# Seams: the second norm works on out * rstd + x, and GpSimd adds the first norm's shift to what is stored

### What does this kernel compute?

```python
def _layernorm(x, axis=-1, eps=1e-05):
    m = jnp.mean(x, axis=axis, keepdims=True)
    v = jnp.var(x, axis=axis, keepdims=True)
    return (x - m) / jnp.sqrt(v + eps)

...
    x = x + _layernorm(_L1_attn_ref(_layernorm(x, axis=-1), ...), axis=-1)
    x = x + _layernorm(_L1_ffn_ref(_layernorm(x, axis=-1), ...), axis=-1)
```

### Which lines change?

`y = out * rstd + x` takes the place of `(out - mean) * rstd` and of the addition behind it: one VectorE instruction makes y, and the second norm works on y, which differs from the new x by one number per token only, so that its normalised value is the same. GpSimd adds that number (the shift, -mean * rstd) to y and writes the new x over the old one, to be stored. A block's y and its statistics for the second norm are taken in the block's own step; `xn` comes one step later, `xh` two and `xl` three steps later. The loads of x now wait for the store that frees their buffer.

```diff
     def gpsimd(self, pool, b):
         r = b % self.RING
-        pool.wait_ge(self.x_loaded[r], 16 * (b // self.RING + 1))
-        pool.wait_ge(self.normed, b + 1)
-        pool.tensor_tensor(self.x_new[:, r, :], self.x_new[:, r, :], self.x_in[:, r, :], ALU.add).then_inc(self.x_ready, 1)
+        pool.wait_ge(self.y_ready, b + 1)
+        pool.wait_ge(self.shifted[0], b + 1)
+        pool.tensor_tensor(self.x[:, r, :], self.y[:, r, :], self.shift[0][:, b:b + 1].to_broadcast([P, D]),
+                           ALU.add).then_inc(self.x_ready, 1)
...
     def load(self, sp, b):
+        r = b % self.RING
         if b >= self.RING:
-            sp.wait_ge(self.x_ready, b - self.RING + 1)
+            sp.wait_ge(self.stored[r], 16 * (b // self.RING))
...
     def scalar(self, act, s):
...
         if s < TB:
             self.root(act, 0, s)
-        if not last and 0 <= s - 1 < TB:
-            self.root(act, 1, s - 1)
...
             act.wait_ge(self.turned, b + 1)
             act.activation(self.turned_to[0][:, :, b * P:(b + 1) * P], ...
                            ACT.Copy).then_inc(self.hi, 1)
+        if s < TB:
+            self.root(act, 1, s)
...
     def vector(self, dve, s):
         if s < TB:
             self.ready(dve, s)
             self.statistics(dve, 0, s, self.out(s))
         if not last and 0 <= s - 1 < TB:
-            dve.wait_ge(self.x_ready, s)
-            self.statistics(dve, 1, s - 1, self.x_new[:, (s - 1) % self.RING, :])
-        if s < TB:
-            dve.wait_ge(self.rooted[0], s + 1)
-            dve.reciprocal(...).then_inc(self.inverted[0], 1)
...
-            dve.tensor_scalar(self.x_new[:, s % self.RING, :], self.out(s), self.mv[0][:, s, 0:1], self.rstd[0][:, s:s + 1],
-                              ALU.subtract, ALU.mult).then_inc(self.normed, 1)
-        if last:
-            return
-        if 0 <= s - 1 < TB:
             self.inverse(dve, 1, s - 1)
-        b = s - 2
-        if 0 <= b < TB:
+            self.shift_of(dve, 1, s - 1)
+        b = s - 3
+        if not last and 0 <= b < TB:
             dve.wait_ge(self.hi, b + 1)
             cols = slice(b * P, (b + 1) * P)
             dve.tensor_tensor(self.turned_to[1][:, :, cols], ...
+        if s < TB:
+            r = s % self.RING
+            self.inverse(dve, 0, s)
+            dve.wait_ge(self.x_loaded[r], 16 * (s // self.RING + 1))
...
+            dve.wait_ge(self.inverted[0], s + 1)
+            dve.scalar_tensor_tensor(self.y[:, r, :], self.out(s), self.rstd[0][:, s:s + 1], self.x[:, r, :],
+                                     ALU.mult, ALU.add).then_inc(self.y_ready, 1)
+            self.shift_of(dve, 0, s)
+            if not last:
+                dve.wait_ge(self.y_ready, s + 1)
+                self.statistics(dve, 1, s, self.y[:, r, :])
...
                     if b >= 2:
-                        pe.wait_ge(way.normed, b - 1)
+                        pe.wait_ge(way.y_ready, b - 1)
```

More of the change, by code:

```diff
@@ L248 @@
     RING = 4
+    STEPS = TB + 3
     def __init__(self, core, name, consts, x_src, x_dst, out, ready, tiles, turned_to=None, turn_banks=None):
@@ L254, in __init__ @@
         self.out, self.ready, self.turn_banks, self.turned_to = out, ready, turn_banks, turned_to
-        self.x_in, self.x_new, self.xn, self.small = tiles
+        self.x, self.y, self.xn, self.small = tiles
         small = lambda n, i: self.small[:, n * TB * 6 + i * TB:n * TB * 6 + (i + 1) * TB]
@@ L269, in __init__ @@
         self.shifted = [sem(f"shifted{i}") for i in range(2)]
-        self.normed, self.x_ready, self.xn_ready = sem("normed"), sem("x_ready"), sem("xn_ready")
+        self.y_ready, self.x_ready, self.xn_ready = sem("y_ready"), sem("x_ready"), sem("xn_ready")
         self.turned, self.hi, self.lo = sem("turned"), sem("hi"), sem("lo")
@@ L276, in tiles @@
     def tiles(sb):
-        return (sb("x_in", [P, Seam.RING, D])[:, :, :], sb("x_new", [P, Seam.RING, D])[:, :, :],
+        return (sb("x", [P, Seam.RING, D])[:, :, :], sb("y", [P, Seam.RING, D])[:, :, :],
                 sb("xn", [P, 2, D])[:, :, :], sb("small", [P, Seam.SMALL])[:, :])
     def load(self, sp, b):
+        r = b % self.RING
         if b >= self.RING:
-            sp.wait_ge(self.x_ready, b - self.RING + 1)
-        sp.dma_start(self.x_in[:, b % self.RING, :], self.src[b]).then_inc(self.x_loaded[b % self.RING], 16)
+            sp.wait_ge(self.stored[r], 16 * (b // self.RING))
+        sp.dma_start(self.x[:, r, :], self.src[b]).then_inc(self.x_loaded[r], 16)
     def sync(self, sp):
         for b in range(TB):
-            if b + self.RING < TB:
-                self.load(sp, b + self.RING)
             sp.wait_ge(self.x_ready, b + 1)
-            sp.dma_start(self.dst[b], self.x_new[:, b % self.RING, :]).then_inc(self.stored[b % self.RING], 16)
+            sp.dma_start(self.dst[b], self.x[:, b % self.RING, :]).then_inc(self.stored[b % self.RING], 16)
+            if b and b - 1 + self.RING < TB:
+                self.load(sp, b - 1 + self.RING)
         for i in range(self.RING):
@@ L317, in scalar @@
                 act.wait_ge(self.turned, b - 1)
-            act.activation(self.xn[:, b % 2, :], self.x_new[:, b % self.RING, :], ACT.Identity, scale=self.rstd[1][:, b:b + 1],
+            act.activation(self.xn[:, b % 2, :], self.y[:, b % self.RING, :], ACT.Identity, scale=self.rstd[1][:, b:b + 1],
                            bias=self.shift[1][:, b:b + 1]).then_inc(self.xn_ready, 1)
@@ L333, in inverse, with shift_of @@
         dve.reciprocal(self.rstd[i][:, b:b + 1], self.std[i][:, b:b + 1]).then_inc(self.inverted[i], 1)
+    def shift_of(self, dve, i, b):
         dve.wait_ge(self.inverted[i], b + 1)
@@ L365, in vector @@
                               self.turned_to[0][:, :, cols].bitcast(F32), ALU.subtract).then_inc(self.lo, 1)
+        if s < TB:
+            r = s % self.RING
+            self.inverse(dve, 0, s)
+            dve.wait_ge(self.x_loaded[r], 16 * (s // self.RING + 1))
+            if s >= self.RING:
+                dve.wait_ge(self.x_ready, s - self.RING + 1)
+                if not last:
+                    dve.wait_ge(self.xn_ready, s - self.RING + 1)
+            dve.wait_ge(self.inverted[0], s + 1)
+            dve.scalar_tensor_tensor(self.y[:, r, :], self.out(s), self.rstd[0][:, s:s + 1], self.x[:, r, :],
+                                     ALU.mult, ALU.add).then_inc(self.y_ready, 1)
+            self.shift_of(dve, 0, s)
+            if not last:
+                dve.wait_ge(self.y_ready, s + 1)
+                self.statistics(dve, 1, s, self.y[:, r, :])
     def tensor(self, pe, b):
@@ L1654, in _ @@
                 act.activation(sel_gu[0:GU_GROUPS, :, :].rearrange("g s n -> g (s n)"), scale_gu, ACT.Copy).then_inc(scale_hi, 1)
-                for s in range(TB + 2):
+                for s in range(Seam.STEPS):
                     way.scalar(act, s)
```

### Where does the old version spend its time?

How to read it: one execution, slowest core, us unless ns; L and a number is a source line. 1 busy time by engine, 2 the same in 40 slices (tenths; PEclk the granted TensorE clock), 3 DMA queues, 4 the chain that set the end, 5 groups by cost and what they waited for, 6 DMA issues and landing times. The chain is left out here.

```text
span 1927.2 us, 28065 instructions
## 1 busy us (share of the span) xinstructions
PE 1703.8 (88%) x8922; PEld 1326.4 (69%) x8922; DVE 1060.8 (55%) x2304; ACT 794.7 (41%) x1756; POOL 639.7 (33%) x622
## 2 busy tenths in 40 slices
PE   4979999857999928999999999999999999999675
PEld 3845555544777716877887877878778778878553
DVE  4477777374555463645545645555555455555644
ACT  3137777632222232533533444444445335334331
POOL 3023222333332232532532543433334425323401
PEclk9979999987999959999999999999999999999878
DMA  3621211122112021000000010000000000000212
GB/s 111 147 46 40 37 19 19 31 71 59 45 33 72 0 65 39 23 6 28 22 5 28 22 33 0 27 27 5 22 27 22 5 27 22 16 0 12 81 41 87
DMA packets 69897, 68.63 MB, mean 36 GB/s; under 512 B 10549, under 2 KB 47047, under 8 KB 69818
## 3 DMA queue, kind: packets, MB, share of 16 engines
q1 hardware_dynamic: 69832, 67.82, 13.2%
HBM read 53.75 MB, written 13.63 MB: 35 GB/s over the span
## 5 line engine op out<-in xcount | busy, mean ns | idle before, releaser
L1169 POOL TENSOR_TENSOR a_probs<-a_probs,a_rinv 128x128 f32<-128x128 f32 (+7 forms) x256 | 285.7, 1148 | 629.2 <-DVE a_rinv L1360 629.2
L1378 DVE TENSOR_TENSOR a_pt_l<-bank,a_pt_h 128x256 fp32r<-128x256 f32 (+1 forms) x448 | 222.5, 499 | 405.5 <-ACT a_pt_h L1281 401.4
L1281 ACT ACTIVATE a_pt_h<-bank 128x256 fp32r<-128x256 f32 (+1 forms) x448 | 199.3, 445 | 566.6 <-PE bank L1519 566.1
L1323 DVE CUSTOM_DVE_ANT_0 a_probs<-slot,mask 128x1024 f32<-128x1024 f32 (+7 forms) x256 | 192.9, 754 | 66.6 <-PE slot L379 59.8
L828 DVE CUSTOM_DVE_ANT_0 a_junk<-slot,mask 128x128 f32<-128x128 f32 (+7 forms) x256 | 181.2, 752 | 58.3 <-PE slot L850 56.7
L1519 PE MATMUL bank<-ident,a_probs 128*128 128x128 f32 x1152 | 202.3, 276 | 6.6 <-POOL a_probs L1169 5.4
L1243 ACT ACTIVATE a_probs<-a_probs,a_low 128x1024 f32<-128x1024 f32 (+7 forms) x256 | 197.5, 774 | 23.7 <-DVE a_low L1323 22.8
L379 PE MATMUL bank<-a_pt_h,a_vh 128*128 128x256 f32 (+1 forms) x448 | 178.1, 398 | 15.6 <-DVE a_vl L1316 15.6
L812 ACT ACTIVATE a_pt<-bank 128x512 f32<-128x512 f32 (+3 forms) x384 | 161.1, 498 | 56.1 <-PE bank L877 53.7
L379 PE MATMUL slot<-a_kh,a_qh 128*128 128x512 f32 (+3 forms) x384 | 138.1, 360 | 37.4 <-DVE a_ql L1316 14.1
L1519 PEld LDWEIGHTS bank<-ident,a_probs 128*128 128x128 f32 x1152 | 143.6, 141 | 36.6 <-POOL a_probs L1169 6.2
(11 more groups left out here) (286 smaller groups left out, 3618.1 us busy)
## 6 DMA issues: line engine op xcount, KB each, us to landing
wq_raw<-in_L_attn_w_q SPq DMA_DIRECT2D x32, 256.0 KB, 6.1
a_wo_raw<-in_L_attn_w_o SPq DMA_DIRECT2D x32, 256.0 KB
f_raw<-in_L_ffn_qweight_gu SPq DMA_DIRECT2D x80, 64.0 KB, 2.3
s_x_in<-x_after SPq DMA_DIRECT2D x4, 1024.0 KB, 5.6
a_q_stack<-q_parts SPq DMA_DIRECT2D x30, 128.0 KB
f_raw<-in_L_ffn_qweight_down SPq DMA_DIRECT2D x10, 256.0 KB, 3.3
q_first<-q_parts SPq DMA_DIRECT2D x18, 128.0 KB, 4.7
acc<-in_L_attn_resid SPq DMA_DIRECT2D x2, 1024.0 KB, 5.4
```

Of the source, the lines that this page charges most:

```text
L1169: pool.tensor_tensor(block_of(u, b), block_of(u, b), rinv[:, u % NB, b:b + 1].to_broadcast([P, width(u, b)]), ALU.mult).then_inc(norm_done, 1)
L1281: act.activation(pt_h[:, n % 4, c:HALF], tbank[n % 2][:, c:HALF], ACT.Copy).then_inc(pt_hi, 1)
L1323: dve.tensor_tensor_reduce(block_of(u, b), slot_of(n)[:, 0:w], mask[:, T - w:T], 1.0, 3e38, ALU.add, ALU.min, low[:, i, b:b + 1]).then_inc ...
L1378: dve.tensor_tensor(pt_l[:, n % 4, c:HALF], tbank[n % 2][:, c:HALF], pt_h[:, n % 4, c:HALF].bitcast(F32), ALU.subtract).then_inc(pt_lo, 1)
```

### How fast was the old version?

| what | value |
|---|---|
| median of 3 runs | 1930.35 us (1928.24 to 1930.61) |
| the profiled execution | 1928.96 us, span 1927.2 us |
| busy: PE, DVE, ACT, POOL | 1703.8, 1060.8, 794.7, 639.7 us |
| first seam: first statistics to the end of the last `xl` | 399.28 to 442.24 us |
| second seam, the same | 676.14 to 717.06 us |
| 399.50 to 442.00 us: PE, DVE, ACT, POOL busy; granted clock | 27.05, 27.58, 17.77, 10.16 us; 0.82 |
| 676.00 to 718.00 us: the same | 11.45, 27.90, 15.20, 10.13 us; 0.59 |

### What was expected?

Both seams were taken to be bound by VectorE's order of instructions; savings of 10.5 and 7 us, together 17, less 1 to 3 us TensorE may give back, with 1914 us predicted, between 1909 and 1920.

### What happened to the run time?

Faster: a run takes 0.88% less time than it did.

| | before | after |
|---|---|---|
| median | 1930.48 us (6 runs, 1928.24 to 1931.92) | 1913.38 us (6 runs, 1912.63 to 1914.16) |
| ratio to before | | 0.9912, 95% interval 0.9899 to 0.9925 |
| the profiled execution, its span | 1928.96 us, 1927.2 us | 1912.63 us, 1910.9 us |
| first seam, first statistics to the end of the last `xl` | 42.96 us | 34.33 us (399.89 to 434.22) |
| second seam, the same | 40.92 us | 34.54 us (668.58 to 703.12) |

A forecast was written before the change was run, and what follows sets the result against it.

The forecast's parts named there:

- VectorE's wait before `xl`: Both seams: VectorE stands still 1.36 us a step before `xl`; putting `xl` a step later makes that wait go.
- The steps: Estimated 3.6 us a step in the first seam, 3.6 plus an addition of 0.7 in the second's later steps.
- The seams: First seam 32.5 us instead of 42.96, second 34 instead of 40.92: 10.5 and 7 us, together 17.
- TensorE's amount of work: First seam: products, turn and hot tiles need 3.2 to 3.8 us a step, which may give back 1 to 3 us.
- blocks no longer wait for GpSimd's addition: In the seams, no block waits for GpSimd's 1.26 us any more.
- about as much work: VectorE in the seams: y reads two operands, like the `xl` row of 0.69 us, in place of a normalisation.
- the root of the first norm hides: In the seams, the first norm's root has the shift and `xl` of earlier blocks to hide behind.
- The way to slower: GpSimd's add holds VectorE up 1.26 us in all 16 steps: 20 us against 17 saved, 1933 us; slower had chance 0.02.

### Why was the prediction right?

- **The main cause.** VectorE's wait before `xl`, 1.36 us or a little more for every block but the last, was named as what goes: 10.3 and 10.2 us of it in the two seams before, 1.4 and 1.4 us after, 17.7 us less. Moving `xl` one step later in the kernel before, and nothing else, took 1911.35 us; putting it back in the changed kernel took 1931.28 us, the time of before. The two seams together took 83.9 us before, 68.9 after the change, 69.0 with `xl` alone moved and 87.2 with it alone put back. The gain is that one index; the new formula and the rest of the new order added nothing to it that shows.
- **The steps.** Estimated 3.6 us in the first seam and 4.3 us in the second with its addition; measured 3.57 and 4.27 us. The whole was forecast at 1914 us and came to 1913.38. That it came so near is in part luck: the 15.0 us by which the seams are shorter, taken from the median of before, make 1915.5 us.
- **The seams.** The second was counted at 34 us and took 34.54. The first was counted at 32.5 us, with 1 to 3 us to be given back by TensorE; it took 34.33, and the wait for TensorE is 1.8 us. The prediction gave TensorE's amount of work as the reason, 3.2 to 3.8 us a step, but the wait lies in steps 2 and 3 alone, behind a projection that ran at 0.50 of full clock: with products that nobody reads in its idle time the clock was 1.00, the wait was gone and the seam took 32.26 us. So this term had the right size for another reason than the one given.
- **What was credited wrongly.** I counted it as a gain that blocks no longer wait for GpSimd's addition; these waits were 0.7 and 1.0 us in the two seams before. The new formula alone, in the old order, took 1930.86 us, no gain; its second seam was 1.7 us longer. I had let VectorE keep about as much work, but in the second seam y takes 0.75 us where the subtract-and-multiply took 0.55 us, 1.6 us in eight blocks. The Trainium skill's page "VectorE: DVE Perf Modes", section "The perf-mode tier table", gives a float32 `tensor_scalar` from SBUF, which the subtract-and-multiply is, twice the rate of a `tensor_tensor`; the trace has 0.55 us against 0.69 us for a `tensor_tensor` and 0.75 us for y, the same way but less.
- **The order, not only the lag.** That the root of the first norm hides was right (VectorE waited 0.4 and 0.7 us for roots in the two seams), but it needs the second norm's root at the end of ScalarE's step: with that root put back to the next step the reciprocals waited 8.8 us and the kernel took 1920.74 us.
- **The way to slower.** I feared that GpSimd's addition holds VectorE up for its whole length in all 16 steps. In the change it does so once, for 0.2 us (the unpacking of weights at the end of the first seam, 1.20 in place of 1.01 us), though it can do more: with the addition done twice the kernel took 1917.08 us, 3.7 us more, since a small instruction with two SBUF inputs, the second norm's shift, had to wait for the addition's end (0.56 in place of 0.16 us). In the change the single addition of 1.04 us is over before the next such instruction.
- **What stays open.** The seams are 15.0 us shorter and the median 17.1 us lower, so 2.1 us of the gain are not accounted for. They are less than the noise outside the seams: in the profiled executions of all thirteen runs the rest of the kernel took between 1840.1 and 1844.9 us (1843.3 before, 1842.0 after), and before alone ran between 1925.83 and 1932.10 us. One piece of it can be named. In the profiled execution of before, a stretch of the last layer that the change does not touch, from the first normalisation of `acc` (1820.0 us) to the first copy into `acc` (1871.6 us), took 51.6 us, against 49.4 us after; with `xl` put back and with the formula alone, kernels as slow as before, it took 49.6 and 49.7 us, so these 2.2 us are of that execution and not of the change. Differences of some 2 us between medians say nothing here; the length of the seams says more (34.33 and 34.54 us in the change, 34.38 and 34.54 us when it was run again).

### What carries over to other kernels?

In a pipeline of engines that each work in order, look for the instruction that needs an answer to something its own engine sent out in the same step; move it a step later or behind other work, and price the gain as at most that wait times the number of steps (17.7 us of waits went here, and the seams became 15.0 us shorter). Try the lag alone before rewriting what is computed: here one index got all of it. What the bounding engine has left is then compared with the second busiest one, at the clock which that one will have there.

### What did the runs show of the hardware that I had not expected?

- A small VectorE instruction between a long one and its reader is free: the reader starts 0.78 us after y with the shift between and 0.79 us without it.
- A VectorE instruction of 128x1 with two SBUF inputs was held until the end of GpSimd's addition (0.56 in place of 0.16 us), while aggregation and reciprocal beside it were not.
- A VectorE instruction with one tensor, the unpacking of 128x1536 weights, is held as well: 1.01 us with no addition beside it, 1.20 us where it started 0.39 us before the addition's end (the change) and 1.45 us where it started 0.63 us before it (`xl` moved alone). It ended 0.8 us behind the addition both times.
- GpSimd's addition of 128x512 takes 1.04 us with one broadcast operand, 1.26 us with two full ones.
